# Low-rank terms at full array height, and their product with the gelus in four column groups

**Profile.** The page is one execution under the profiler, slowest core; times in us unless marked ns, Lnnn a source line. Parts: engine busy times, 40 slices in busy tenths (PEclk is TensorE's granted clock), DMA queues, the critical chain, the costliest instruction groups (busy, mean ns, idle before and its releaser), DMA issues.

```text
span 3665.8 us, 72241 instructions; the slowest of 8 cores (3642.7 to 3665.8 us)
## 1 busy us (share of the span) xinstructions
PE 3125.9 (85%) x21688; PEld 2065.9 (56%) x21688; DVE 3074.1 (84%) x2688; ACT 2816.3 (77%) x4264; POOL 940.2 (26%) x1331
## 2 busy tenths in 40 slices
PE   6666578988989889989889889899889888788897
PEld 2333245656656556666566556666556565565676
DVE  0999978889989899999989899898999899898600
ACT  4777667887888968888888978978788877878332
POOL 6222313022421133120431234211430224101132
PEclk9888789999999999999999999999999999998998
DMA  7468788546545465446545465455544444443576
GB/s 117 70 95 104 119 168 169 144 140 157 157 125 143 131 159 150 135 130 170 151 134 145 128 165 148 119 148 147 165 139 143 138 133 137 117 123 111 158 226 181
DMA packets 300965, 517.04 MB, mean 141 GB/s; under 512 B 45784, under 2 KB 97368, under 8 KB 299104
## 3 DMA queue, kind: packets, MB, share of 16 engines
q1 hardware_dynamic: 268544, 421.07, 40.3%
q0 software_dynamic: 13984, 72.32, 12.8%
q10 hardware_dynamic: 18064, 19.02, 1.9%
HBM read 550.90 MB, written 57.29 MB: 166 GB/s over the span
## 4 chain that ended last, share of the span: by engine, by line
PE 42%; DVE 19%; ACT 19%; issue 16%; DMA 2%; POOL 1%; DVEq 1%; ACTq 1%; SPq 0%; POOLq 0%
DVE hq L1014 13%; PE ps_f L710 7%; PE ps_f L674 7%; ACT da L859 7%; PE ps_dbx L528 6%; PE ps_f L560 6%; PE ps_y L548 5%; DVE hm L1024 5%; ACT L859 3%; ACT hh L919 2%; PE ps_f L616 2%; ACT L919 1%; DMA wr<-w_scr 1%; PE ps_f L575 1%; ACT L792 1%
## 5 line engine op out<-in xcount | busy, mean ns | idle before, releaser
L1014 DVE TENSOR_TENSOR_SCAN hq<-da,state,ps_dbx 128x512 bf16<-128x512 f16 x1536 | 1855.1, 1262 | 244.4 <-PE ps_dbx L528 209.4
L859 ACT ACTIVATE da<-delta,prm_sb 128x512 f16<-128x512 f32 x2048 | 1349.7, 713 | 135.8 <-DVE hq L1014 124.4
L528 PE MATMUL ps_dbx<-dp,vt 128*128 128x256 bf16 x4096 | 639.3, 281 | 261.8 <-DVE hq L1014 257.0
L1014 DVE TENSOR_TENSOR_SCAN hq<-da,ps_dbx 128x512 bf16<-128x512 f16 x512 | 585.0, 1197 | 131.6 <-PE ps_dbx L528 130.9
L528 PEld LDWEIGHTS ps_dbx<-dp,vt 128*128 128x128 bf16 x4096 | 378.0, 100 | 493.4 <-issue 403.0
L1024 DVE TENSOR_TENSOR hm<-hq,crep 128x2048 bf16<-128x2048 bf16 x512 | 641.5, 1253 | 0.2 <-DVE hq L1014 0.2
L548 PE MATMUL ps_y<-hm,cst_sb 128*128 128x512 bf16 x2048 | 562.4, 400 | 2.9 <-DVE hm L1024 2.9
L674 PE MATMUL ps_f<-y,wr 128*128 128x256 bf16 x4096 | 500.3, 277 | 67.8 <-ACT hh L919 25.6
L1147 POOL CAST state<-hq 128x4 f32<-128x4 bf16 x384 | 71.7, 187 | 1805.6 <-DVE hm L1024 1805.6
L560 PE MATMUL ps_f<-xT,wr 128*128 128x512 bf16 x2048 | 498.7, 388 | 42.0 <-DMA wr<-wts 16.5
L674 PEld LDWEIGHTS ps_f<-y,wr 128*128 128x128 bf16 x4096 | 398.6, 99 | 171.3 <-issue 97.8
(11 more groups left out here) (92 smaller groups left out, 2549.5 us busy)
## 6 DMA issues: line engine op xcount, KB each, us to landing
wr<-w_scr SPq DMA_DIRECT2D x1487, 256.0 KB, 3.0
w_scr<-wts POOLq DMA_DIRECT2D x30, 1024.0 KB, 12.8
crep<-c_scr POOLq DMA_DIRECT2D x32, 512.0 KB, 4.1
outT<-rr ACTq DMA_DIRECT2D x16, 1024.0 KB, 5.7
wr<-wts POOLq DMA_DIRECT2D x49, 256.0 KB, 5.4
wr<-w_scr SPq DMA_DIRECT2D x96, 128.0 KB, 2.5
xt_scr<-xt POOLq DMA_DIRECT2D x8, 1024.0 KB, 12.8
wr<-xt_scr SPq DMA_DIRECT2D x64, 128.0 KB, 3.3
```

The source lines that it names most:

```text
L528: i = t.matmul(ps_dbx[s % 2][:, tb * 256:(tb + 1) * 256], vt[g % 2][:, tb * P:(tb + 1) * P], dp[:, k * 1024 + tb * 256:k * 1024 + (tb + 1) ...
L859: s_.activation(da[:, (e % NDA) * T:(e % NDA + 1) * T], delta[g % 2][:], AF.Exp, scale=a_col(dt, 2 * k + n)).then_inc(s_da, 1)
L1014: v.tensor_tensor_scan(hq[:, at:at + T], da[:, (e % NDA) * T:(e % NDA + 1) * T], ps_dbx[s % 2][:, n:2 * T:2], first, OP.mult, OP.add).then ...
```

**Timings so far.**

| what | value |
|---|---|
| time, median of 3 runs | 3662.59 us (3660.92 to 3675.15) |
| profiled execution, span of its slowest core | 3665.8 us |
| spans of the 8 cores in it | 3642.7 to 3665.8 us |
| busy: TensorE, VectorE, ScalarE, GpSimd | 3125.9, 3074.1, 2816.3, 940.2 us |
| the chain that ended last | PE 42%, DVE 19%, ACT 19%, issue 16%, DMA 2% |
| mean granted TensorE clock, cores 0 to 7 | 0.953 to 0.957 |
| L686, 16 rows x 128 columns, x512 | 78.7 us busy |
| L697, 128 rows x 16 columns, x512 | 61.4 us busy |
| L722, 17 rows x 128 columns, x128 | 24.8 us busy |
| L926 (ScalarE, T2's copy), x16 | 7.2 us busy, 453 ns each |
| 1500 to 2000 us: PE, DVE, ACT busy | 452.35, 454.11, 419.93 us of 500 |
| 3450 to 3666 us: PE, DVE, ACT busy | 183.42, 0.69, 58.94 us of 216 |

**Computes.**

```python
lt = x[:, 1:17]                       # 16 tokens of each sequence
even, odd = lt[:, ::2, :], lt[:, 1::2, :]
m1 = (even[:, :4, :, None] * odd[:, :4, None, :]).reshape(B, H, D)    # H = 4096, D = 1024
m2 = (even[:, 4:, :, None] * odd[:, 4:, None, :]).reshape(B, D, H)
h = x @ W1.T + scale * einsum('bsd,bhd->bsh', x, m1) + b1
h = gelu(h)
out = h @ W2.T + scale * einsum('bsh,boh->bso', h, m2) + b2
x = layernorm(x + out)
```

**Patch.** The arrays of the low-rank terms get 128 partitions, the rows beyond the first 16 (17) zeroed once by GpSimd, so L686 and L722 contract over 128 rows. T2's weights become 32 columns wide (16 of them zero), and its 32 matmuls go in turn to four column groups of the array, which write partitions 0, 32, 64 and 96 onward of the bank; the four partial sums are added by L722's contraction, whose other operand now holds the same rows four times. ScalarE's copy of T2 becomes two instructions. TensorE waits at its start for all of GpSimd's setup. The two diagonal matrices of the first chunks move into the gelus' buffer, and the first gelu waits until they have been used.

```diff
-N_SETUP = 5
+N_SETUP = 9
...
-    cdiag = [nc.alloc_sbuf_tensor(f"cdiag{j}", [P, 4 * P], BF16) for j in range(2)]
-    ddiag = [nc.alloc_sbuf_tensor(f"ddiag{j}", [P, P], BF16) for j in range(2)]
+    cdiag = [hh[:, j * 4 * P:(j + 1) * 4 * P] for j in range(2)]
+    ddiag = [hh[:, (8 + j) * P:(9 + j) * P] for j in range(2)]
...
-    lt2 = nc.alloc_sbuf_tensor("lt2", [P, 32 * 16], BF16)
-    ltrow = nc.alloc_sbuf_tensor("ltrow", [16, DM], BF16)
+    lt2 = nc.alloc_sbuf_tensor("lt2", [P, 32 * 32], BF16)
+    ltrow = nc.alloc_sbuf_tensor("ltrow", [P, DM], BF16)
...
-    su = nc.alloc_sbuf_tensor("su", [16, 4 * TH], BF16)
-    e2v = nc.alloc_sbuf_tensor("e2v", [16, TH], F32)
-    e2z = nc.alloc_sbuf_tensor("e2z", [17, DM], BF16)
-    su2 = nc.alloc_sbuf_tensor("su2", [32, TH], BF16)
+    su = nc.alloc_sbuf_tensor("su", [P, 4 * TH], BF16)
+    e2v = nc.alloc_sbuf_tensor("e2v", [P, TH], F32)
+    e2z = nc.alloc_sbuf_tensor("e2z", [P, DM], BF16)
+    su2 = nc.alloc_sbuf_tensor("su2", [P, TH], BF16)
...
             for q in range(4):
-                i = t.matmul(ps[0:16, 0:TH], cst[0:16, K_SEL + q * 16:K_SEL + (q + 1) * 16],
-                             ltrow[0:16, q:DM:4], start=(q == 0), stop=(q == 3))
+                for r in range(4):
+                    i = t.matmul(ps[32 * r:32 * r + 16, 0:TH], cst[0:16, K_SEL + q * 16:K_SEL + (q + 1) * 16],
+                                 ltrow[0:16, q:DM:4], start=(q == 0), stop=(q == 3))
...
-                                     ltrow[0:16, (m % 8) * P:(m % 8 + 1) * P],
-                                     su[0:16, (m // 8) * TH:(m // 8 + 1) * TH],
+                                     ltrow[:, (m % 8) * P:(m % 8 + 1) * P],
+                                     su[:, (m // 8) * TH:(m // 8 + 1) * TH],
...
-                i = t.matmul(ps[0:16, 0:TH], lt2[:, kt * 16:(kt + 1) * 16], hh[:, kt * TH:(kt + 1) * TH],
-                             start=(kt == 0), stop=(kt == 31))
+                r = 32 * (kt % 4)
+                i = t.matmul(ps[r:r + 32, 0:TH], lt2[:, kt * 32:(kt + 1) * 32], hh[:, kt * TH:(kt + 1) * TH],
+                             start=(kt < 4), stop=(kt >= 28))
...
-                    t.matmul(ps[:, e * TH:(e + 1) * TH], e2z[0:17, q * P:(q + 1) * P], su2[0:17, :],
+                    t.matmul(ps[:, e * TH:(e + 1) * TH], e2z[:, q * P:(q + 1) * P], su2[:],
...
-        t.wait_ge(s_setup, 1)
+        t.wait_ge(s_setup, N_SETUP)
...
         def gelu(it):
             _, c, h, u = it
+            if (c, h, u) == (0, 0, 1):
+                s_.wait_ge(s_yq, 4 * (NDT - 1) + 1)
...
-            s_.activation(su2[0:16, :], ps[0:16, 0:TH], AF.Copy,
-                          scale=prm[0:16, C_SCL:C_SCL + 1]).then_inc(free(it[:3]), 1)
+            s_.activation(su2[0:96, :], ps[0:96, 0:TH], AF.Copy, scale=prm[0:96, C_SCL:C_SCL + 1])
+            s_.activation(su2[96:112, :], ps[96:112, 0:TH], AF.Copy,
+                          scale=prm[96:112, C_SCL:C_SCL + 1]).then_inc(free(it[:3]), 1)
...
+            p.memset(su[:], 0.0).then_inc(s_setup, 1)
+            p.memset(ltrow[:], 0.0).then_inc(s_setup, 1)
+            p.memset(e2v[:], 0.0).then_inc(s_setup, 1)
             p.wait_ge(s_setup, N_SETUP)
...
         p.dma_start(out=cst[:], in_=cst_in).then_inc(s_cst, 16)
-        p.dma_start(out=e2z[16:17, :], in_=b2_in).then_inc(s_b2, 16)
+        p.memset(e2z[:], 0.0).then_inc(s_setup, 1)
+        p.wait_ge(s_setup, 1)
+        p.dma_start(out=e2z[112:113, :], in_=b2_in).then_inc(s_b2, 16)
```

More of the change, by code:

```diff
@@ L539, in sum_states @@
                     t.wait_ge(s_dd, g + 1)
-                    t.matmul(ps_y[:], ddiag[g % 2][:], xc_tile(g), start=True, stop=False)
+                    t.matmul(ps_y[:], ddiag[g % 2], xc_tile(g), start=True, stop=False)
                 else:
@@ L902, in ltrow_copy @@
             _, b = it
-            s_.copy(ltrow[:, 0:512], bank(it)[0:16, :]).then_inc(free(it), 1)
-            s_.copy(ltrow[:, 512:1024], bank(("LRA2", b))[0:16, :]).then_inc(free(("LRA2", b)), 1)
+            s_.copy(ltrow[0:16, 0:512], bank(it)[0:16, :]).then_inc(free(it), 1)
+            s_.copy(ltrow[0:16, 512:1024], bank(("LRA2", b))[0:16, :]).then_inc(free(("LRA2", b)), 1)
         def e2_copy(it):
@@ L910, in e2_copy @@
                 s_.wait_ge(s_e2, b)
-            s_.copy(e2v[:], ps[0:16, 0:TH]).then_inc(free(it), 1)
+            for r in range(4):
+                i = s_.copy(e2v[32 * r:32 * r + 16, :], ps[32 * r:32 * r + 16, 0:TH])
+            i.then_inc(free(it), 1)
         def gelu(it):
             _, c, h, u = it
+            if (c, h, u) == (0, 0, 1):
+                s_.wait_ge(s_yq, 4 * (NDT - 1) + 1)
             for v in (u - 1, u):
@@ L1102, in conv_diag @@
             w = prm[:, C_CWD + j * 5:C_CWD + j * 5 + 4]
-            p.tensor_tensor(cdiag[n % 2][:].rearrange("p (k e) -> p k e", k=4),
+            p.tensor_tensor(cdiag[n % 2].rearrange("p (k e) -> p k e", k=4),
                             ident.unsqueeze(1).broadcast_to([P, 4, P]),
@@ L1111, in d_diag @@
                 p.wait_ge(s_yq, 4 * (g - 2) + 1)
-            p.tensor_scalar(ddiag[g % 2][:], ident, prm[:, C_CWD + j * 5 + 4:C_CWD + j * 5 + 5], None,
+            p.tensor_scalar(ddiag[g % 2], ident, prm[:, C_CWD + j * 5 + 4:C_CWD + j * 5 + 5], None,
                             OP.mult).then_inc(s_dd, 1)
@@ L1201, in lora_scale @@
             p.wait_ge(*emptied(("UT", c, h)))
-            p.tensor_tensor(su[:].rearrange("p (k t) -> p k t", k=4),
+            p.tensor_tensor(su[0:16, :].rearrange("p (k t) -> p k t", k=4),
                             ut.unsqueeze(1).broadcast_to([16, 4, TH]),
@@ L1208, in lora_even @@
             p.wait_ge(*emptied(("LRB", b)))
[L1209 to L1212, removed]
+            p.tensor_tensor(e2z[0:112, :].rearrange("p (k t) -> p k t", k=4),
+                            e2v[0:112, :].unsqueeze(1).broadcast_to([112, 4, TH]),
+                            prm[0:112, C_M2:C_M2 + 4].unsqueeze(2).broadcast_to([112, 4, TH]),
+                            OP.mult).then_inc(s_e2, 1)
         p.dma_start(out=cst[:], in_=cst_in).then_inc(s_cst, 16)
-        p.dma_start(out=e2z[16:17, :], in_=b2_in).then_inc(s_b2, 16)
+        p.memset(e2z[:], 0.0).then_inc(s_setup, 1)
+        p.wait_ge(s_setup, 1)
+        p.dma_start(out=e2z[112:113, :], in_=b2_in).then_inc(s_b2, 16)
         for s in range(S0, S1):
@@ L1317 @@
         for q in range(4):
-            prm[q * 4 + i, C_M2 + i] = 1.0
+            prm[q * 4 + i::32, C_M2 + i] = 1.0
             cst[8 + 2 * i, K_SEL + q * 16 + q * 4 + i] = 1.0
```

**Predicted.** TensorE and VectorE were taken to share the limit, each waiting 257 us for the other. The sum was 3662.6 - 23 (between scans) - 4 (after) + 1 (start) = 3637, likeliest 3640 us, range 3612 to 3672.

**After the run.** Change in run time: -0.85%.

| | before | after |
|---|---|---|
| time, median of 5 runs | 3662.59 us | 3636.49 us |
| ratio, 95% interval | | 0.9915 (0.9885 to 0.9944) |
| profiled execution, slowest core | 3665.8 us | 3625.6 us |
| start to the first scan, mean of 8 cores | 83.0 us | 83.7 us |
| first scan to the last gate, mean of 8 cores | 3362.5 us | 3334.9 us |

The change made the kernel 0.85% faster, 31 us by the ratio. The last three lines are worked out per core, from the start of the first scan and the start of the last product with z (the last VectorE instruction). They show a mean gain of 35 us in the two profiled executions: 27.6 between the scans, 8.1 after them, 0.7 lost at the start.

What follows compares the result with a forecast made beforehand.

Steps and rivals of the forecast that it cites:

- T2's size: Product with the gelus on TensorE: four column groups side by side, 3.59 us to 1.1 us, 2.5 us less, 16 times: 40 us.
- The way to the slower side: Column groups do not overlap and each change costs 0.09 us: 512 matmuls cost 46 us more, about 3680 us; slower 0.10.
- The short matmuls: Groups of four on TensorE, 0.54 us against 0.45 at full height: 0.09 us less in 128 and 64 groups, 17 us.
- A flat half of TensorE's saving: Between the scans, half of TensorE's (35 + 15) us counts: 25 us, less 2 us for ScalarE, 23 us.
- After the last scan: Two products remain, each gaining about 1.2 us as their matmuls hide the gelus, with 2 us of short groups: 4 us.
- At the start: The zeroing of e2z stands before the first loads: 1 us more.
- The second copy on ScalarE: T2's scale copy becomes two: 0.45 us more of ScalarE, 16 times, mostly hidden; 2 us taken off between the scans.
- either theory: For eight-in-a-row T2: 28 matmuls take 3.0 to 3.3 us if neighbours must differ in group, or 0.95 us if order is irrelevant.

**Why the prediction came out right, and where two of its terms were off.**

**The outcome.** The kernel became 0.85% faster (ratio 0.9915, 0.9885 to 0.9944; 3636.5 us against 3662.6), where 3640 us was forecast. The main cause is that the product with the gelus (T2) runs in four column groups side by side. With the groups kept and the first contraction's short matmuls put back to 16 rows, the kernel had the whole gain: ratio 0.992 (0.9905 to 0.9935), beside 0.992 (0.99 to 0.994) for the whole change on the same chip. (The second contraction's 64 short groups stayed at full height in it, since they add the four partial sums; their share, some 13 us of TensorE by the rows and so perhaps 6 of the 29 us, an estimate, was not tried apart.) With full height alone, in both contractions, it had 0.9954 (0.9938 to 0.997).

**T2's size was right.** The prediction took 1.1 us for its 32 matmuls in place of 3.6. The trace shows 28 in 0.88 us and four in 0.24, 1.12 together: 31 ns a matmul, where it was 112. The Trainium skill, "TensorEngine Tiling (Array Packing)", section "Theoretical Speedup", gives up to 4 times for a small dimension of at most 32. The trace agrees: 3.6 times. The way to the slower side, that each change of group costs 0.09 us, did not come true: at 31 ns there is no room for it. When eight matmuls in a row went to one group, they took 67 ns each, so a change of group at every matmul helps and costs nothing.

**The short matmuls were mis-sized by more than half.** The prediction counted 0.09 us for a group of four short ones, from the 0.54 us that four took against 0.45. That holds only one of the two switches. The other lies ahead of the group: between the scans, the 16 ordinary matmuls before it took 1.84 us up to a 16-row group and 1.75 up to one of full height, while the group went from 0.54 to 0.43. So a group gives 0.20 us there, 34 us of TensorE over 168 groups, where 15 were counted; after the last scan it gives 0.10 to 0.22. The Trainium skill, "TensorEngine Tiling (Array Packing)", section "Key Properties", says that changing the tiling mode drains the engine. By that rule one pays on both sides of a group. The trace agrees that both sides cost time, 0.09 and 0.11 us; it does not show the drain itself.

**A flat half of TensorE's saving was the wrong share.** The prediction took half of 50 us between the scans, less 2 for ScalarE, 23 us. Some 70 us were saved there (14 products at 2.5 and 168 groups at 0.20), and 27.6 us felt, 0.4. The two errors, saving too small and share too large, cancelled. Nor is 0.4 a rule, because the parts do not add: full height alone brought 17 us, the groups alone 29, both together 29, and the second contraction's full height, counted in both parts, explains only some 6 of the 17 that are missing.

What was lost is not VectorE's waiting for ScalarE, though the profile's names suggest it: with the first contraction's full height on top of the groups, VectorE's waits put down to TensorE's products fell by 42 us (232.1 to 189.7) and those put down to ScalarE's exponentials grew by 42 (26.2 to 68.7). The scans begin at the same few distances after the products under either name, 0.92 us after the first product at the place that was followed, so they wait for products throughout. The saving was lost on TensorE itself. Its busy time between the scans fell from 2837 to 2823 us and its idle time rose from 491 to 505; 13 of these 14 us are waits until ScalarE has emptied a bank or written a result, 8 of them with the gelus. ScalarE is held up by its table loads, 1283 ns each and some 660 us in the kernel. With the functions that need them replaced by Square, the same step took 18 us off TensorE's busy time, added only 2 us of waits for ScalarE, and was worth 19 us by the ratios (0.9384 against 0.9436) and 13 by the traces. That full height pays once ScalarE is relieved is shown by that run. That it is these waits which take the gain otherwise is read from the traces, and no run took one of them away by itself.

**After the last scan** 4 us were forecast and 8.1 came: 1.6 us for each of two products (1.2 forecast, the waits on the gelus as foreseen, 0.71 us), and some 4 us for 24 short groups at 0.10 to 0.22, where 2 were counted. In a second run of the whole change 6.2 came, at a clock of 0.944 there instead of 0.954. **At the start** 1 us was forecast; the loads began 1.57 us later, and the first scan came 0.7 us later on the mean core. The second copy on ScalarE, counted at 2 us, was not tried by itself.

What stays open is the clock. Between the scans TensorE was granted 0.953 of its full speed in both runs of the whole change and 0.956 before and with groups only; in the last chunk of scans (3000 to 3420 us) it was 0.935 in the whole change, 0.947 before and 0.951 with groups only. On 2837 busy us, 0.3% is some 8 us of TensorE, an estimate, and about what its busy time fell short of the 22 us that 112 short groups at 0.20 should have given between the scans. So the clock may have taken a few of the microseconds that full height did not bring. With Square in place of Gelu and Silu the two clocks were closer, 0.964 and 0.965, so that run does not part the clock from ScalarE's waits. Why the clock was lower, no run shows.

**What to carry to other kernels.**

A product with few output columns and a long contraction costs as much as a full one until it is dealt in turn to the column groups; if another contraction follows, that one can add the partial sums for nothing. Where a matmul of fewer rows stands between full ones, price both switches, the one before it too. Price a second saving from the waits that the first one leaves, not from those before, and look at the waits of the engine that saves: here what TensorE no longer computed it spent waiting for ScalarE. And when the name of what ended a wait changes but the time does not, compare the distances from each of the things waited for before believing the name.

**What the runs showed of the hardware.**

- Matmuls of 128 rows and 32 columns, 256 long, took 31 ns each when they alternated between four column groups (28 in 0.88 us), and 67 ns each in runs of eight to one group (28 in 1.88 us). As 16-column matmuls in one group they took 112 ns, the same as full ones. The 67 ns were not expected by either theory; why runs of one group do not take 112 is not explained.
- A group of four 16-row matmuls between full ones cost 0.20 us more than at 128 rows with zeros, half of it ahead of the group (1.84 and 0.54 us against 1.75 and 0.43).
- A scan that waited for products began 0.16, 0.30 or 0.37 us after their semaphore in most cases, also where the profile put the wait down to the exponentials, which had ended 0 to 0.67 us before.
- Taking the table loads of ScalarE away (with Gelu and Silu as Square) brought 0.992 to 0.9384, some 195 us out of 660 us of loads, although ScalarE was busy only 78% of the span. Each load took 1283 ns.
